# Projection of two head groups with W's high and low parts in one matmul, halves added on VectorE

### What is the reference?

```python
h = maximum(layernorm(x), 0)                                 # x: 4096 x 1024 float32
seq = (h @ W_seq).reshape(N, H, DH)                          # 16 heads of 64
score1 = einsum('nhd,d->hn', seq, a1); score2 = einsum('nhd,d->hn', seq, a2)
scores = leaky_relu(score1[:, :, None] + score2[:, None, :], 0.2)
scores = scores + (1.0 - adj)[None] * -65500.0               # adj: 4096 x 4096 of 0 and 1
hidden = einsum('hij,jhd->ihd', softmax(scores), seq).reshape(N, D)
out = x + elu(hidden @ W_out + b_out)
```

### What was edited?

For chunks 2 and 3, the x high part is multiplied with W's high and low parts in one matmul of 390 columns, which write two neighbouring areas of 195 in the PSUM bank; the x low part times W's high part is added to the first. VectorE's takes of y and b add the two areas (a reduction over two) in place of a scaling copy. y stays scaled by X_SCALE x W_SCALE, and later constants undo it: in the exponentials, the factors and the products. The column of ones behind each head is set anew to the scaled value by GpSimd.

```diff
+def kept(c):
+    return 1.0 if c < JOINT_FROM else 1.0 / Y_UNSCALE
...
+JOINT_FROM = 2
...
                 for c in range(1, NP):
+                    if c >= JOINT_FROM:
+                        pool.wait_ge(prod_made, products_of(c - 2))
+                        pool.memset(seqs[c % 2][:, 0:CH[c], :, DH:DC], kept(c)).then_inc(ones_made, 1)
                     top_of_all(c)
...
+                def multiply_jointly(y, left, k, c):
+                    both = (wx, wy)[c % 2][:, :, k, 0:COLS[c]]
+                    pe.matmul(y[:, 0:2 * COLS[c]].rearrange("p (x d) -> p x d", x=2), left[:, 0, k, :], both,
+                              start=k == 0, stop=k == K - 1, skip_group_check=True)
+                    return pe.matmul(y[:, 0:COLS[c]], left[:, 1, k, :], both[:, 0, :], start=False, stop=k == K - 1,
+                                     skip_group_check=True)
...
-                        i = multiply(yb[:, q % 2, 0:COLS[c]], hTs[slot(v)], k, weights(c), 0, COLS[c])
+                        if c < JOINT_FROM:
+                            i = multiply(yb[:, q % 2, 0:COLS[c]], hTs[slot(v)], k, weights(c), 0, COLS[c])
+                        else:
+                            i = multiply_jointly(yb[:, q % 2], hTs[slot(v)], k, c)
...
-                        act.activation(ex[:, m, hs], diff[:, 0:CH[c]], ACT.Exp, scale=power).then_inc(ex_made, 1)
+                        act.activation(ex[:, m, hs], diff[:, 0:CH[c]], ACT.Exp, scale=power / kept(c)).then_inc(ex_made, 1)
...
                 def take_b(q):
...
+                        parts = yb[:, q % 2, 0:2 * COLS[c]].rearrange("p (x d) -> p d x", x=2)
+                        dve.tensor_reduce(to, parts[:, BCOL[c]:COLS[c], :], AX_X, ALU.add).then_inc(b_taken, 1)
...
                 def take_y(q):
...
+                        parts = yb[:, q % 2, 0:2 * COLS[c]].rearrange("p (x d) -> p d x", x=2)
+                        dve.tensor_reduce(to, parts[:, 0:BCOL[c], :].rearrange("p (h d) x -> p h d x", d=DH), AX_X, ALU.add
+                                          ).then_inc(y_taken, 1)
...
-                        dve.wait_ge(ones_made, 2)
+                        dve.wait_ge(ones_made, max(c + 1, 2))
...
-                        dve.scalar_tensor_tensor(prod[:, m], seq_of(h)[:, ts, :], E_SCALE * LO_SCALE,
+                        dve.scalar_tensor_tensor(prod[:, m], seq_of(h)[:, ts, :], E_SCALE * LO_SCALE / kept(c),
```

More of the change, by code:

```diff
@@ L1041, in take_b @@
                     dve.wait_ge(y_done, q + 1)
-                    dve.tensor_scalar(bs[:, H0[c]:H0[c] + CH[c], t], yb[:, q % 2, BCOL[c]:COLS[c]], Y_UNSCALE, None, ALU.mult
-                                      ).then_inc(b_taken, 1)
+                    to = bs[:, H0[c]:H0[c] + CH[c], t]
+                    if c < JOINT_FROM:
+                        dve.tensor_scalar(to, yb[:, q % 2, BCOL[c]:COLS[c]], Y_UNSCALE, None, ALU.mult).then_inc(b_taken, 1)
+                    else:
+                        parts = yb[:, q % 2, 0:2 * COLS[c]].rearrange("p (x d) -> p d x", x=2)
+                        dve.tensor_reduce(to, parts[:, BCOL[c]:COLS[c], :], AX_X, ALU.add).then_inc(b_taken, 1)
                 def take_y(q):
@@ L1049, in take_y @@
                         dve.wait_ge(prod_made, products_of(c - 2))
-                    dve.tensor_scalar(seqs[c % 2][:, 0:CH[c], t, 0:DH],
-                                      yb[:, q % 2, 0:BCOL[c]].rearrange("p (h d) -> p h d", d=DH), Y_UNSCALE, None, ALU.mult
-                                      ).then_inc(y_taken, 1)
+                    to = seqs[c % 2][:, 0:CH[c], t, 0:DH]
+                    y = yb[:, q % 2, 0:BCOL[c]].rearrange("p (h d) -> p h d", d=DH)
+                    if c < JOINT_FROM:
+                        dve.tensor_scalar(to, y, Y_UNSCALE, None, ALU.mult).then_inc(y_taken, 1)
+                    else:
+                        parts = yb[:, q % 2, 0:2 * COLS[c]].rearrange("p (x d) -> p d x", x=2)
+                        dve.tensor_reduce(to, parts[:, 0:BCOL[c], :].rearrange("p (h d) x -> p h d x", d=DH), AX_X, ALU.add
+                                          ).then_inc(y_taken, 1)
                 def take_b0(i):
@@ L1099, in factors @@
                     dve.wait_ge(z_made, c + 1)
-                    dve.tensor_scalar(F[:, hs, :, 0], z[:, hs], 0.0, ALPHA - 1.0, ALU.max, ALU.mult).then_inc(f_args_made, 1)
-                    dve.tensor_scalar(F[:, hs, :, 1], z[:, hs], 0.0, 1.0 - ALPHA, ALU.min, ALU.mult).then_inc(f_args_made, 1)
+                    dve.tensor_scalar(F[:, hs, :, 0], z[:, hs], 0.0, (ALPHA - 1.0) / kept(c), ALU.max, ALU.mult).then_inc(f_args_made, 1)
+                    dve.tensor_scalar(F[:, hs, :, 1], z[:, hs], 0.0, (1.0 - ALPHA) / kept(c), ALU.min, ALU.mult).then_inc(f_args_made, 1)
                 def masks(u):
```

### What did one profiled run look like?

The page is one execution under the profiler, slowest core; times in us unless marked ns, Lnnn a source line. Parts: engine busy times, 40 slices in busy tenths (PEclk is TensorE's granted clock), DMA queues, the critical chain, the costliest instruction groups (busy, mean ns, idle before and its releaser), DMA issues.

```text
span 674.8 us, 18813 instructions; the slowest of 8 cores (672.4 to 674.8 us)
## 1 busy us (share of the span) xinstructions
PE 659.7 (98%) x7732; PEld 570.3 (85%) x7732; DVE 537.8 (80%) x1081; ACT 521.0 (77%) x912; POOL 73.7 (11%) x45
## 2 busy tenths in 40 slices
PE   6999999999999999999999999999999999999997
PEld 4566666666999999999999999999899999689854
DVE  7897888888897898798469999854989784699836
ACT  5564668887798989898659997971998889589614
POOL 0136545564000000000000000000000000000000
PEclk9999999999999999999999999999999999999999
DMA  8999998962453342443343545371666695000303
GB/s 245 322 311 317 281 278 271 339 225 95 126 158 111 95 111 85 121 102 103 97 125 112 153 137 153 110 221 62 173 170 208 172 211 184 1 18 27 101 1 124
DMA packets 30362, 105.57 MB, mean 156 GB/s; under 512 B 3381, under 2 KB 3893, under 8 KB 30150
## 3 DMA queue, kind: packets, MB, share of 16 engines
q1 hardware_dynamic: 30278, 104.38, 51.9%
HBM read 85.46 MB, written 18.91 MB: 155 GB/s over the span
## 4 chain that ended last, share of the span: by engine, by line
PE 87%; DVE 6%; DMA 2%; issue 2%; ACT 2%; SPq 0%; DVEq 0%; ACTq 0%
PE acc L699 31%; PE yb L617 15%; PE yb L619 15%; PE yb L618 15%; PE acc L612 2%; PE xT L612 2%; DMA hT<-hT_by_tile 1%; DVE prod L1136 1%; DMA vals<-w_seq 1%; PE acc L682 1%; PE acc L683 1%; PE acc L684 1%; DVE vals L1144 1%; DVE m L1109 1%; DVE acc_sb L1185 1%
## 5 line engine op out<-in xcount | busy, mean ns | idle before, releaser
L835 ACT ACTIVATE m<-arow,bs 128x512 int8<-128x512 f32 x480 | 306.0, 710 | 24.7 <-PE acc L699 18.9
L699 PE MATMUL acc<-vals,m 128*128 128x130 f16 x3968 | 242.3, 220 | 0.0
L699 PEld LDWEIGHTS acc<-vals,m 128*128 128x128 fp8e4 x3968 | 234.5, 98 | 1.7 <-issue 0.2
L617 PE MATMUL yb<-wy,hT 128*128 128x260 f16 (+1 forms) x512 | 133.6, 261 | 2.7 <-DVE bs L1042 1.6
L619 PE MATMUL yb<-wy,hT 128*128 128x260 f16 (+1 forms) x512 | 133.2, 260 | 0.0
L618 PE MATMUL yb<-wy,hT 128*128 128x260 f16 (+1 forms) x512 | 132.9, 260 | 0.0
L617 PE MATMUL yb<-wx,hT 128*128 128x195 f16 (+1 forms) x416 | 115.6, 278 | 3.7 <-DVE wx L1019 2.9
L619 PE MATMUL yb<-wx,hT 128*128 128x195 f16 (+1 forms) x416 | 115.5, 278 | 0.0
L618 PE MATMUL yb<-wx,hT 128*128 128x195 f16 (+1 forms) x416 | 115.5, 278 | 0.0
L1144 DVE SCALAR_TENSOR_TENSOR vals<-vals,prod 128x520 f16<-128x520 f16 x128 | 83.6, 695 | 15.2 <-ACT vals L854 14.9
L854 ACT ACTIVATE vals<-prod 128x520 f16<-128x520 f32 x128 | 74.5, 633 | 4.4 <-DVE prod L1136 4.2
(11 more groups left out here) (192 smaller groups left out, 897.3 us busy)
## 6 DMA issues: line engine op xcount, KB each, us to landing
hT<-hT_by_tile SPq DMA_DIRECT2D x87, 512.0 KB, 4.3
seq_y<-x SPq DMA_DIRECT2D x31, 512.0 KB, 10.1
hT_by_tile<-hT SPq DMA_DIRECT2D x20, 512.0 KB, 7.8
m<-adj SPq DMA_DIRECT2D x12, 512.0 KB, 10.3
arow<-a_by_head SPq DMA_DIRECT2D x16, 256.0 KB, 6.3
wst<-w_out SPq DMA_DIRECT2D x8, 512.0 KB, 5.9
hT_by_tile<-prod SPq DMA_DIRECT2D x6, 512.0 KB, 9.1
hT_by_tile<-hid SPq DMA_DIRECT2D x6, 512.0 KB, 7.5
```

Of the source, the lines that this page charges most:

```text
L617: pe.matmul(y, left[:, 0, k, :], hi[:, k, c0:c1], start=k == 0, stop=False)
L699: i = pe.matmul(acc[:, it, m * 2 * DC:(m + 1) * 2 * DC], mask[:, j, it * P:(it + 1) * P], vals[:, u % V_SLOTS, j, m, 0:2 * DC], start=b == ...
L835: i = act.activation(m1s[m1_slot(u)][:, j, :].bitcast(I8), arow[:, h % AROW_SLOTS, :], ACT.Sign, bias=bs[:, h, b * BLK + j:b * BLK + j + 1])
```

### How long did it take before?

| | before |
|---|---|
| time, median of 3 runs | 677.38 us (677.3 to 677.82) |
| profiled execution, its own time | 676.56 us |
| its span on the slowest core | 674.8 us |
| spans of the eight cores | 672.4 to 674.8 us |
| granted TensorE clock of the cores | 0.997 to 1.0 |
| PE busy | 659.7 us (98%), 7732 matmuls |
| PEld busy | 570.3 us (85%) |
| DVE busy | 537.8 us (80%) |
| ACT busy | 521.0 us (77%) |
| POOL busy | 73.7 us (11%) |
| chain that ended last | PE 87%, DVE 6%, DMA 2%, issue 2%, ACT 2% |

### What was expected?

The prediction took TensorE, at full clock, to bound the kernel where the change acts, with VectorE close behind. Lost 2.5 us (1.5 and 1.0), gained 1.2 us, net +1.3 us: 678.7 us, range 676.8 to 681.0 us.

### Faster or slower?

The edit hardly moved the run time (+0.27%).

| | before | after |
|---|---|---|
| median time | 677.43 us (676.92 to 677.82) | 678.88 us (678.26 to 680.65) |
| ratio, with 95% interval | | 1.0027 [1.0019, 1.0036] |
| spans of the cores, profiled execution | 672.4 to 674.8 us | 675.0 to 678.4 us |
| granted clock of the cores, profiled execution | 0.997 to 1.0 | 0.993 to 0.998 |
| matmuls | 7732 | 7220 |

The account below looks back on a forecast made before the run.

Parts of the forecast that it names:

- The gain, 1.0 to 1.5 us, from 512 matmuls less at about 2 ns each that do not depend on columns: Chunks 2 and 3: 8 x 64 = 512 matmuls dropped; TensorE gains 1.0 to 1.5 us where nothing else holds it.
- A take costs 0.2 us more: VectorE's takes of y: each about 0.2 us longer, 64 of them 12.8 us in all, most falling into idle time.
- VectorE has under 5% left in 344 to 390 us, and TensorE must wait for 1.5 us there: 344 to 390 us: longer takes add 2.6 us to VectorE; TensorE, with two PSUM buffers, waits an estimated 1.5 us.
- the 13 takes counted on in that stretch: 344 to 390 us: at one take per 3.6 us, some 13 takes add 2.6 us to VectorE.
- Another 1.0 us at the opening of chunk 3 and near 500 to 515 us: Opening of chunk 3 and near 500 to 515 us: another 1.0 us lost, the two places together.
- TensorE's clock at full speed: Where the change acts: TensorE is busy all the time with its clock at full speed; no loss put on it.
- 2.5 - 1.2 = +1.3 us: Whole kernel: 2.5 us lost to VectorE's longer takes, 1.2 us gained by the joint matmul, net +1.3 us.

### Why was the prediction right, and what it left out?

The main cause: VectorE's take of y takes 0.2 us longer (550 ns instead of 352), and where chunks 2 and 3 open, TensorE waits for just these takes. With the takes alone made as short as before (they then leave out the second area), the changed kernel took 675.44 us against 676.77 us of the kernel before, a ratio of 0.9981: the joint matmul gains 1.3 us. The change as a whole took 1.0027 times the time of before [1.0019, 1.0036], so the longer takes cost 0.0046 of the time, 3.1 us. With the long takes kept and the joint matmul split into two again, the kernel took 679.61 us (1.0043), so the joint matmul is not what costs. Of the 3.1 us, 2.0 us are longer waits of TensorE, and an estimated 0.7 to 0.9 us a fall of its clock behind the longest of them.

- *The gain, 1.0 to 1.5 us, from 512 matmuls less at about 2 ns each that do not depend on columns.* Right. 24 matmuls of 195 columns took 2.02 us, 8 pairs of 390 and 195 took 2.00 us, and the kernel with short takes was 1.3 us faster than before. The Trainium skill, "TensorE: Matmul & The Clock Gate", section "Wait — 56ns, not 53.3ns?", puts that fixed cost at about 2.5 ns for a matmul at full clock; by that page 512 of them would be an estimated 1.3 us. The measured 1.3 us agrees. That a third of the weight loads went too brought nothing that can be seen.
- *A take costs 0.2 us more, by the reduction of 384 values that was already in the kernel (555 ns).* Right: 550 ns.
- *VectorE has under 5% left in 344 to 390 us, and TensorE must wait for 1.5 us there.* Right in kind, a little high: the wait at 362 us grew from 0.81 to 1.87 us and one of 0.16 us came at 380 us, 1.2 us together. Of the 13 takes counted on in that stretch, five lie on the chain, at 0.2 us each. With short takes for the first five tiles of each chunk only, the kernel took 676.46 us (0.9995), which shows that the next tiles count too: with the first wait back at 0.91 us, the one at 380 us became 0.75 us.
- *Another 1.0 us at the opening of chunk 3 and near 500 to 515 us.* Right in size for the first place, wrong for the second. The opening gave 0.81 us (wait 1.73 to 2.54 us, four takes on the chain). Near 500 to 515 us nothing was lost: TensorE waited for nothing there, although VectorE had been busy for 14.79 of 15 us. Full is not late.
- *TensorE's clock at full speed.* This step failed: the full speed of the kernel before was taken over for the kernel after, and a fall was put at nothing without a reason. The wait of 2.54 us was long enough that on six of eight cores of the profiled execution the clock fell to 1.2 GHz shortly after it, which took some 1.7 us from each of them. With the same wait filled with matmuls that nobody reads, the clock stayed at full speed on all eight cores there, and the ratio was 1.0014 [1.0005, 1.0023] in place of 1.0027. So 0.9 us of the 1.7 us reached the time, or 0.7 us by the kernel with the same waits and three matmuls, which ran beside the filled wait on one chip (1.0043 against 1.0014, less 1.3 us for the matmuls). The rest probably did not because the time is that of the slowest core, and the slowest cores of before had delays of their own (in its profiled execution, a wait of 1.1 us for a load on core 0, and a clock of 0.96 in the first 40 us on cores 2 and 4).

The sum, then: waits of 1.06 + 0.81 + 0.16 = 2.0 us, less the gain of 1.3 us, is +0.7 us, beside 0.95 us measured with the wait filled; the fall of the clock brings up to 0.9 us more, and the measured ratio stands for 1.8 us in all. The prediction had 2.5 - 1.2 = +1.3 us, and 678.7 us for a median of 678.88 us. That its total is so near is in part luck: waits that were estimated 0.5 us too high stood in for a fall of the clock that was not seen coming.

Not tried: where the 0.2 us between 0.7 and 0.95 us goes, and the change and the filled wait in one series of runs. Each ratio is to the kernel before in its own series, so that the 0.9 us has both intervals' width, and the series of the change has more clock lost than this fall (averaged over cores and runs, 2.4 us of full-speed work, where the kernel with the same waits and three matmuls has 1.7 us and the one with the wait filled 0.7 us).

### What carries over to other kernels?

Fewer and wider matmuls over the same columns save only the small fixed part of each, here about 2.5 ns (1.3 us for 512 matmuls); if the sum then moves to another engine, ask at which moments the matmuls wait for that engine, and count its longer instructions there, not over the whole kernel. A busy share of 98% says that work will be pushed later; only a wait that ends last there says that time is lost, and a wait that was removed can show up at the next one. Any change that lengthens an idle stretch of TensorE should be charged with a possible fall of its clock behind it, and filling the stretch with matmuls that nobody reads is a quick test for that.

### What did the runs show of the hardware?

A wait of 1.73 us left the clock at full speed on all eight cores. With the change, waits of 2.2 to 2.6 us at the same place brought it to 1.2 GHz on six cores, on some from the first matmul behind the wait on, on the last 1.3 us later, for 3.0 to 3.5 us; on the other two, waits of 2.3 and 2.6 us did not. With the joint matmul undone and the long takes kept, it fell on five cores, behind waits of 2.3 to 2.5 us, and on a sixth core a wait of 2.5 us left it at full speed. So the length of the wait alone does not decide it; what else does was not tried. The idle stretch need not be long beside the kernel: it was 0.4% of it.

A level that is neither 2.4 nor 1.2 GHz showed near the end of the profiled execution of after, in windows of core 0:

```profile
664.00:666.00 2.00, 2.00 (x12) 0.84 (x11) 1.17 (x2) 0.81 (x2) 0.00 (x0) 0.81 0.46 186
666.00:668.00 2.00, 2.00 (x17) 1.66 (x16) 1.17 (x2) 0.41 (x1) 0.00 (x0) 0.81 0.53 219
```

Before, the clock was 1.00 there on that core. After, all eight cores came to 0.81 near their end, and cores 2 and 3 also earlier, here core 3:

```profile
592.00:594.00 2.00, 2.00 (x34) 2.00 (x32) 1.97 (x3) 2.00 (x5) 0.00 (x0) 0.81 0.35 76
```

Before, every core was at 1.00 from 483 to 670 us. In the faster kernel with short takes, cores 4 to 7, one whole die, were at 0.81 to 0.83 in 664 to 666 us and the other die at 1.00; with three matmuls and long takes it was cores 6 and 7, at 668 to 670 us. So it came without the longer takes, and it came without the joint matmul; no run left out both but the kernel before, which did not show it. It is one reason why the profiled execution (680.17 us) lies above its median: its slowest core, core 3, lost 0.7 us of full-speed work to it in 590 to 596 us and over 1 us near the end, beside its wait of 1.1 us for a load. Whether the change has a part in it is open.
